# Dense part of a graph layer: where the big weight is turned, where the features are normalised, and how many output buffers there are

## The chip, the cores and the metric

The kernel runs on one core of a Trainium2 chip. The metric is device time in microseconds (us) of that core for one execution of the whole program, from its first to its last instruction and a little around it. Lower is better.

## The reference, cut to what matters

Two graph layers run on 3125 nodes with 64 features, each behind a layer norm and a relu, and each added to its input. The second one, in which all of the change lies, is a graph attention with 8 heads followed by a dense part:

```
feat  = (x @ fc_w.T)                      # 64 -> 8 x 64
alpha = softmax over the edges of a target node of leaky_relu(el[src] + er[dst])
rst   = segment_sum(alpha * feat[src])    # per node 8 x 64 = 512 values
h = batchnorm(rst + gat_bias)             # over the nodes, 512 features
h = relu(h @ w1.T + b1)                   # 512 -> 1024
h = h @ w2.T + b2                         # 1024 -> 64
out = x + batchnorm(h)                    # over the nodes, 64 features
```

## The kernel before, in words

The last two phases matter. Every engine has its own instruction stream, and semaphores order the streams. The streams of one phase stand in one block, at whose end all engines meet.

**`phase_layer1`** (L1551) is the attention. The edges are sorted by target and gathered in 55 groups of 8 tiles of 128 edges (POOL gathers L1626, ACT stores each group and keeps its source logits in the tile `el`, L1645). They are then worked off in five chunks of 16, 14, 12, 8 and 5 groups. For each chunk there is a softmax and then a loop over windows of 8 tiles that sums weighted rows into the accumulator `acc1`. In the softmax (`softmax` on PE, L1692, `segments` on DVE, L1757) PE turns the logits into rows (L1698, L1699), DVE makes running maxima along them (`tensor_tensor_scan`, L1777 and L1778), PE takes their ends (L1704), DVE carries them over, PE turns the maxima back (L1714), ACT takes the exponential (L1638). In the sums PE multiplies gathered rows by a one-hot weight (L1729), at addresses that are read at run time. All of this is one dependent chain of PE and DVE; ACT and the queues are mostly idle by the last chunk.

**`phase_dense1`** (L1925) is the dense part. In order:

- SP issues the loads of fc_w, w2, seven small vectors (three of them `gat_bias`, `bn1_gamma`, `bn1_beta`) and, two buffers at a time, the eight blocks of 128 x 512 of w1 (L1982 to L1994).
- PE waits for all but w1, then turns w1 (8 blocks, L2027), w2 (L2031) and fc_w (L2034); ACT copies each result out of PSUM (L2086, L2088, L2093). Only then comes the rest.
- DVE takes the reciprocals of the softmax sums and scales the accumulators by them in seven pieces (L2131 to L2135). PE turns the scaled accumulators (L2046), ACT copies them (L2102), PE multiplies by fc_w (L2058), and DVE writes `feat`, adds the bias (L2141) and takes the statistics (L2144). The 3136 node columns are handled in 7 chunks of 448.
- The main loop over the 7 chunks: ACT normalises a chunk into the tile `hn` in four pieces (L2110); PE makes the 8 blocks of the hidden layer (L2065), ACT applies relu (L2116), PE multiplies by w2 into `psY` (L2013), DVE adds b2 (L2155).
- DVE takes the statistics of all 7 chunks (L2158), and the scale and shift of the second batch norm follow.
- The output loop has 5 steps: ACT normalises 640 columns (L2121), PE turns them (L2076), DVE adds x (L2167), SP stores (L2001). `yn`, `psZ` and `fin` have one buffer each, and ACT begins a step after DVE has ended the one before (L2123).

Of the kernel before, what the change touches and what calls it, by code (L numbers as in the profile page):

```python
# [1550 lines left out]
def phase_layer1(nc, E, sem):  # L1551
# [11 lines left out]
    with ExitStack() as st:  # L1563
        def tmp(name, shape, dt=F32):
# [5 lines left out]
        el = tmp("el", [P, NT, H])  # L1570
# [40 lines left out]
         s_ends, s_E, s_carry, s_C, s_M, s_Mt, s_sub, s_exp, s_diag, s_f, s_xi, s_lane8) = (sem("y_" + k) for k in names)  # L1611
        hd = E.hg.rearrange("p (t f) -> p t f", f=W)

# [3 lines left out]
        with nc.Block() as block:  # L1617
# [15 lines left out]
            def _(act):  # L1633
# [46 lines left out]
            def _(pe):  # L1680
# [11 lines left out]
                def softmax(c):  # L1692
# [6 lines left out]
                    nc.tensor.transpose(psE[0:Q, 0:P], E.keyD[:, T0:T0 + Q], E.ident[:, :]).then_inc(s_X, 1)  # L1699
                    pe.wait_ge(s_K, c + 1)  # L1700
# [224 lines left out]
def phase_dense1(nc, E, a, out, sem):  # L1925
# [5 lines left out]
    with ExitStack() as st:  # L1931
# [11 lines left out]
        w1s = E.rows1[:, :, :, :].rearrange("p u t f -> p (u t f)")[:, 0:8 * P].rearrange("p (k c) -> p k c", k=2)  # L1943
        w1T = tmp("w1T", [P, 4, FM * P])
# [11 lines left out]
        hn = tmp("hn", [P, 4, CW])  # L1956
# [4 lines left out]
        yn = tmp("yn", [B, QB * P])  # L1961
        fin = tmp("fin", [P, QB, B])
# [3 lines left out]
        psZ = pst("psZ", [P, QB, B])  # L1966
# [4 lines left out]
        s_w1d = [sem("d_w1d0"), sem("d_w1d1")]  # L1971
        s_outd, s_fcz = sem("d_outd"), sem("d_fcz")
        loads = 1 + 1 + 3 + 1 + 3
        ntp = FM + 2 + 4
# [4 lines left out]
        with nc.Block() as block:  # L1979
            @block.sync  # L1980
            def _(sp):
                sp.dma_start(fcs[:, :, :], a["L1_gnn_fc_w"].rearrange("(h o) c -> o h c", h=8)).then_inc(s_in, 16)  # L1982
                sp.dma_start(w2s[:, :, :], a["L1_gnn_w2"].rearrange("o (m p) -> o m p", p=P)).then_inc(s_in, 16)
                for k, v in enumerate(("L1_gnn_gat_bias", "L1_gnn_bn1_gamma", "L1_gnn_bn1_beta")):
# [3 lines left out]
                                 allow_slow_non_contiguous=True).then_inc(s_in, 16)  # L1988
                for k, v in enumerate(("L1_gnn_b2", "L1_gnn_bn2_gamma", "L1_gnn_bn2_beta")):
                    sp.dma_start(c2[:, k:k + 1], col(a[v], B)).then_inc(s_in, 16)  # L1990
                for m in range(FM):
                    if m >= 2:
                        sp.wait_ge(s_tp, m - 1)
                    sp.dma_start(w1s[:, m % 2], a["L1_gnn_w1"][m * P:(m + 1) * P]).then_inc(s_w1d[m % 2], 16)  # L1994
                sp.wait_ge(s_in, 16 * loads)
                sp.sem_inc(s_out, 1)
                full, left = divmod(N, P)
                ov = out[0:full * P].rearrange("(b p) c -> p b c", p=P)
                with sp.Fori(0, nf - 1) as c:
                    sp.wait_ge(s_fin, c + 1)  # L2000
                    sp.dma_start(ov[:, bass.ds(c * QB, QB), :], fin[:, :, :]).then_inc(s_outd, 16)  # L2001
                    sp.wait_ge(s_outd, c * 16 + 16)
                    sp.sem_inc(s_out, 1)
                sp.wait_ge(s_fin, nf)
                sp.dma_start(ov[:, (nf - 1) * QB:full, :], fin[:, 0:full - (nf - 1) * QB]).then_inc(s_outd, 16)
                sp.dma_start(out[full * P:N], fin[0:left, QB - 1]).then_inc(s_outd, 16)
                sp.wait_ge(s_outd, 16 * (nf + 1))
# [9 lines left out]
            def _(pe):  # L2017
                I = E.ident[0:B, 0:B]
                pe.wait_ge(s_in, 16 * loads)
                for m in range(ntp):  # L2020
                    if m >= 4:
                        pe.wait_ge(s_tpc, m - 3)
                    b = pw[m % 4]
                    if m < FM:
                        pe.wait_ge(s_w1d[m % 2], 16 * (m // 2 + 1))
                        for k in range(4):
                            last = nc.tensor.matmul(b[:, k * P:(k + 1) * P], w1s[:, m % 2, k * P:(k + 1) * P], E.ident[:, :],  # L2027
                                                    start=True, stop=True)
                    elif m < FM + 2:
                        for k in range(4):  # L2030
                            last = nc.tensor.matmul(b[:, k * B:(k + 1) * B], w2s[:, (m - FM) * 4 + k], I, start=True, stop=True)  # L2031
                    else:
                        for k in (0, 1):
                            last = nc.tensor.matmul(b[64 * k:64 * k + 64, 64 * k:64 * k + 64], fcs[:, 2 * (m - FM - 2) + k],  # L2034
                                                    I, start=True, stop=True)
                    last.then_inc(s_tp, 1)
                pe.wait_ge(s_tpc, ntp)
# [14 lines left out]
                for c in range(n):  # L2052
# [19 lines left out]
                with pe.Fori(0, nf) as c:  # L2072
                    pe.wait_ge(s_yn, c + 1)
                    pe.sem_inc(s_taken, 1)
                    for j in range(QB):
                        last = nc.tensor.matmul(psZ[:, j], yn[:, j * P:(j + 1) * P], I, start=True, stop=True)  # L2076
# [3 lines left out]
            def _(act):  # L2080
                act.wait_ge(s_fcz, 1)
                for m in range(ntp):
                    act.wait_ge(s_tp, m + 1)
                    b = pw[m % 4]
                    if m < FM:
                        nc.scalar.activation(w1T[:, :, m * P:(m + 1) * P], b.rearrange("p (k c) -> p k c", k=4), ACT.Copy).then_inc(s_tpc, 1)  # L2086
                    elif m < FM + 2:
                        nc.scalar.activation(w2T[:, (m - FM) * 4:(m - FM) * 4 + 4],  # L2088
                                             b[:, 0:4 * B].rearrange("p (k c) -> p k c", k=4), ACT.Copy).then_inc(s_tpc, 1)
                    else:  # L2090
                        for k in (0, 1):
                            q = slice(64 * k, 64 * k + 64)
                            last = nc.scalar.activation(FC[q, m - FM - 2, q], b[q, q], ACT.Copy)  # L2093
                        last.then_inc(s_tpc, 1)
                act.sem_inc(s_rbc, 2)
                for c in range(n):
                    if c >= 2:
                        act.wait_ge(s_R, (c - 1) * 4)
                    for g in range(4):
# [3 lines left out]
                                             ACT.Copy).then_inc(s_rbc, 1)  # L2103
                act.wait_ge(s_sd, 1)
                nc.scalar.activation(sc1[:, :, 0], sc1[:, :, 0], ACT.Sqrt).then_inc(s_sdd, 1)
                act.wait_ge(s_hn1, 1)
                act.sem_inc(s_h, 4)
                with act.Fori(0, n) as c:
                    for k in range(4):
                        last = nc.scalar.activation(hn[:, k], feat[:, k, bass.ds(c * CW, CW)], ACT.Identity,  # L2110
                                                    bias=sc1[:, k, 2:3], scale=sc1[:, k, 1:2])
                    last.then_inc(s_hn, 1)
# [651 lines left out]
```

## Time and profile before

| what | us |
|---|---|
| time, median of 3 runs | 3071.98 (3069.98 to 3073.11) |
| the profiled execution's own time | 3067.57 |
| its span, first to last instruction | 3065.8 |
| last chunk of the attention, from the logits (L1764) to the end of its sums | 2521.71 to 2680.54 |
| dense part, from its first load (L1982) to the end of the span | 2680.82 to 3065.8 |

Times of rows are us from the start of the span. The profile shows five engines: PE (matrix products; PEld is its weight load), DVE, ACT, POOL, and SP, which issues transfers. An instruction written as `out<-in` names the tile it writes and those it reads. One 32-bit product on PE is two instructions in these rows, one transposition (L1698) is one.

### The profile page before, as it was taken

To read this page: it belongs to the slowest core of one execution; us is meant where nothing else is said; L and a number is where in the kernel's file an instruction comes from. 1 tells how busy PE (TensorE), PEld (TensorE's weight loads), DVE (VectorE), ACT (ScalarE), POOL (GpSimd) and SP (SyncE) were. 2 spreads that over 40 slices of the span, in tenths; PEclk is the share of its full clock that TensorE was granted. 3 is DMA by queue.
4 is the path that set the end of the run, shared out by engine and by line. 5 is a ranking of instruction groups with operands and counts; after the bars stand their busy time and mean duration, and the time that the engine had idled before them with its cause. 6 is when DMAs were issued, how large, how long until landed. Compare 5 with 4: busy or idle time off the path is not lost. (4 is left out here: it accounts for less than half of the span.)

```text
span 3065.8 us, 47305 instructions
## 1 busy us (share of the span) xinstructions
PE 1982.9 (65%) x12997; PEld 1368.1 (45%) x12998; DVE 1672.6 (55%) x3692; ACT 551.5 (18%) x1243; POOL 1311.3 (43%) x1330
## 2 busy tenths in 40 slices
PE   7747666665367777774774674433644756988997
PEld 3434333432244444443663663323534645764333
DVE  5667666665366666664886654444355566642001
ACT  4603323322011111111330001000000000022221
POOL 2107777777177777772000000777777730000000
PEclk9975555555576666665555875555555555589998
DMA  9961111111333333332550841653333431210000
GB/s 142 266 173 44 37 39 39 38 41 28 144 102 98 101 101 101 100 99 87 160 160 7 273 144 13 171 136 80 100 84 95 103 60 41 61 33 0 0 0 10
DMA packets 142999, 269.19 MB, mean 88 GB/s; under 512 B 50539, under 2 KB 57459, under 8 KB 142692
## 3 DMA queue, kind: packets, MB, share of 16 engines
q1 hardware_dynamic: 83428, 158.27, 18.5%
q0 software_dynamic: 50944, 90.02, 12.8%
q10 hardware_dynamic: 8576, 20.29, 1.7%
q8 instruction: 24, 0.39, 0.1%
q14 instruction: 27, 0.22, 0.0%
HBM read 176.44 MB, written 93.60 MB: 88 GB/s over the span
## 5 line engine op out<-in xcount | busy, mean ns | idle before, releaser
L1626 POOL DMA_INDIRECT y_g<-table,srcI x440 | 434.9, 989 | 237.1 <-issue 133.6
L920 POOL DMA_INDIRECT by_src<-payS,RS_row x440 | 434.2, 987 | 205.0 <-issue 139.0
L2627 POOL DMA_INDIRECT by_dst<-payD,RD_row x416 | 403.1, 969 | 192.1 <-issue 129.4
L1729 PE MATMUL y_ps<-rows,y_val 128*128 x1248 | 285.7, 420 | 60.9 <-DVE y_val L1862 58.5
L1729 PEld LDWEIGHTS y_ps<-rows,y_val 128*128 128x128 f32 x1248 | 272.0, 330 | 96.0 <-issue 96.0
L846 PE MATMUL psKV<-scratch,ohDT 128*128 x1320 | 180.7, 282 | 77.5 <-DVE payS L894 77.5
L1862 DVE SCALAR_TENSOR_TENSOR y_val<-y_nodes,keyD,y_lg 128x128 f32 x624 | 170.9, 346 | 107.4 <-issue 107.4
L846 PEld LDWEIGHTS psKV<-scratch,ohDT 128*128 128x128 bf16 x1320 | 136.0, 104 | 139.2 <-issue 104.3
L2065 PE MATMUL d_ps<-d_hn,d_w1T 128*128 128x448 f32 x448 | 184.1, 557 | 17.8 <-ACT d_hn L2110 17.8
L1381 POOL MEMSET scratch<- 1x3200 f32 x1 | 2.8, 2757 | 400.9 <-POOLq L1228 400.9
L208 PE MATMUL RS_psP<-RS_ohlo,RS_ohhi 128*128 128x512 f16 x448 | 98.0, 389 | 79.6 <-DVE RS_ohlo L195 79.6
L2155 DVE TENSOR_SCALAR acc<-d_psY,d_c 64x448 f32 x7 | 4.7, 676 | 240.2 <-PE d_psY L2013 240.2
L2065 PEld LDWEIGHTS d_ps<-d_hn,d_w1T 128*128 128x128 f32 x448 | 82.2, 192 | 119.3 <-issue 89.7
L374 PE MATMUL S_hps<-S_hoh 128*64 128x64 bf16 x416 | 32.4, 241 | 156.3 <-DVE S_hoh L360 156.3
L306 DVE TENSOR_TENSOR RS_tmp<-RS_psL,RS_ohlo 128x512 f32<-128x512 f32 x55 | 38.0, 692 | 173.7 <-PE RS_psL L254 167.5
L208 PE MATMUL RD_psP<-RD_ohlo,RD_ohhi 128*128 128x512 f16 (+7 forms) x424 | 109.2, 437 | 22.1 <-DVE RD_ohlo L195 22.1
L1645 ACT ACTIVATE y_el<-y_g 128x64 f32<-128x64 f32 x55 | 14.4, 261 | 568.9 <-DMA y_g<-table,srcI 568.9
L332 PE MATMUL l_psT<-identb,l_oh 128*128 128x128 bf16 x464 | 59.7, 310 | 86.4 <-DVE l_oh L1036 84.0
L1687 PE MATMUL y_psR<-y_er,y_ohT 128*128 x440 | 60.4, 199 | 76.9 <-DVE y_lg L1878 50.0
L208 PEld LDWEIGHTS RS_psP<-RS_ohlo,RS_ohhi 128*128 128x128 f16 x448 | 51.9, 126 | 124.5 <-DVE RS_ohlo L195 89.3
L374 PEld LDWEIGHTS S_hps<-S_hoh 128*64 128x64 bf16 x416 | 25.5, 150 | 183.3 <-DVE S_hoh L360 183.3
L1249 PE MATMUL a_ps<-a_oh,a_val 128*68 128x64 f32 x928 | 79.6, 249 | 35.8 <-issue 26.8
(566 smaller groups left out, 4104.3 us busy)
## 6 DMA issues: line engine op xcount, KB each, us to landing
by_src<-unset POOLq DMA_DIRECT2D x8, 3770.0 KB
l_rows<-by_src SPq DMA_DIRECT2D x58, 520.0 KB, 3.5
a_rows<-by_src SPq DMA_DIRECT2D x58, 520.0 KB, 4.4
rows<-by_dst_h SPq DMA_DIRECT2D x78, 292.0 KB
by_dst_h<-y_g ACTq DMA_DIRECT2D x55, 292.0 KB, 2.3
RS_line<-line_src SPq DMA_DIRECT2D x57, 256.0 KB, 3.3
lineD<-line_dst SPq DMA_DIRECT2D x57, 256.0 KB, 3.5
y_line<-line_dst SPq DMA_DIRECT2D x57, 256.0 KB, 3.5
```

What stands on the lines that cost most here:

```text
L208: nc.tensor.matmul(R.psP[par][:, i:, :], R.ohhi[:, par, i].rearrange("p k c -> p (k c)"), bc(R.ohlo[:, par, i, None, :], [P, GS - i, B]), ...
L332: return nc.tensor.matmul(out, oh.rearrange("p k c -> p (k c)"), E.identb[:, :], start=True, stop=True)
L374: last = nc.tensor.matmul(H.ps[:, :], H.oh[:, q, 0, j], H.oh[:, q, 1, j], start=False, stop=False)
L846: last = nc.tensor.matmul(psKV[:, j], ohDT[:, par, j], E.kv[:, bass.ds(blocks[j], 1), k, :], start=(j % 4 == 0 and k == 0), stop=(j % 4 == ...
L920: nc.gpsimd.indirect_dma_start(out=E.ss_rows, out_offset=bass.IndirectOffsetOnAxis(ap=R.row[:, par, j:j + 1], axis=0), in_=pay[:, par, j, ...
L1249: last = nc.tensor.matmul(psA[:, bass.ds(blocks[j] * B, B)], val[:, u % 2, j], oh[:, u % 2, j], start=False, stop=False)
L1626: nc.gpsimd.indirect_dma_start(out=g[:, par, j, :], out_offset=None, in_=E.table1, in_offset=bass.IndirectOffsetOnAxis(ap=E.srcI[:, i * GS ...
L1687: last_ = nc.tensor.matmul(out[:, j], ohT[:, par, j], er[:, bass.ds(blocks[j], 1), :, :].rearrange("p b k h -> p b (k h)"), start=True, st ...
L1729: nc.tensor.matmul(psA[u][:, bass.ds(at[WIN + j], 1), 0:V], val[:, u, j], rows[:, u, bass.ds(at[j], 1), 0:V], start=False, stop=False)
L1862: last_ = nc.vector.scalar_tensor_tensor(val[:, u, j].rearrange("p (n h) -> p n h", h=H), bc(nodes[:, bass.ds(b * BK, BK)][:, :, None], [P ...
L2065: last = nc.tensor.matmul(ps[m % 4][:, :], w1T[:, k, m * P:(m + 1) * P], hn[:, k], start=(k == 0), stop=(k == 3))
L2627: nc.gpsimd.indirect_dma_start(out=E.sd_rows, out_offset=bass.IndirectOffsetOnAxis(ap=R.row[:, par, j:j + 1], axis=0), in_=pay[:, par, j, ...
```

## The change

1. The turning of w1 moves from the head of the dense part into the softmax of the last attention chunk: PE turns the eight blocks between its first transposition and the wait for DVE's scans. ACT issues the loads of w1 on its own queue and copies the results. The tile `w1T` is now made before the attention and shares its memory with `el`.
2. At the head of the dense part only fc_w is turned. w2 is loaded last and turned after the features. DVE waits for the small vectors before its first reciprocal step.
3. The features are normalised in place, in `feat`, and a chunk ahead: after each of the first four relus of a chunk ACT normalises a quarter of the next chunk. PE reads `feat` at an address that depends on the loop counter.
4. The statistics of the second batch norm are taken chunk by chunk in the main loop.
5. `yn`, `psZ` and `fin` get two buffers each, and the output loop is written out without a loop instruction.

```diff
 def phase_layer1(nc, E, a, sem):
-        el = tmp("el", [P, NT, H])
+        FM = a["L1_gnn_w1"].shape[0] // P
+        el = E.w1T[:, :, :].rearrange("p k c -> p (k c)")[:, 0:NT * H].rearrange("p (t h) -> p t h", h=H)
+        w1s = tmp("w1s", [P, 2, 4 * P])
...
+        def weight_bank(m):
+            return psA[m // 2 % 2][:, m % 2 * 4:m % 2 * 4 + 4, :]
...   (ACT, after the 55 groups)
+                def load(m):
+                    if m >= 2:
+                        act.wait_ge(s_w1t, m - 1)
+                    act.dma_start(w1s[:, m % 2], a["L1_gnn_w1"][m * P:(m + 1) * P]).then_inc(s_w1d[m % 2], 16)
+                load(0)
+                load(1)
+                act.wait_ge(s_lg, NCH)
+                for m in range(FM):
+                    act.wait_ge(s_w1t, m + 1)
+                    if m + 2 < FM:
+                        load(m + 2)
+                    nc.scalar.activation(E.w1T[:, :, m * P:(m + 1) * P], weight_bank(m), ACT.Copy).then_inc(s_w1c, 1)
                 rescale(NCH - 1)
...   (PE, in softmax, behind the transpositions of L1698 and L1699)
+                    if c == NCH - 1:
+                        pe.wait_ge(s_acc, UW + done[c])
+                        for m in range(FM):
+                            pe.wait_ge(s_w1d[m % 2], 16 * (m // 2 + 1))
+                            if m >= 4:
+                                pe.wait_ge(s_w1c, m - 3)
+                            for k in range(4):
+                                last_ = nc.tensor.transpose(weight_bank(m)[:, k], w1s[:, m % 2, k * P:(k + 1) * P], E.ident[:, :])
+                            last_.then_inc(s_w1t, 1)
+                        pe.wait_ge(s_w1c, FM)
                     pe.wait_ge(s_K, c + 1)
...   (dense part: SP issues fc_w, the seven small vectors, then w2; no w1)
...   (PE, head)
-                pe.wait_ge(s_in, 16 * loads)
-                for m in range(ntp):    # w1, w2 and fc_w
+                pe.wait_ge(s_fcs, 16)
+                for m in range(4):      # fc_w alone
...   (PE, after the features; ACT copies both halves before the square root of L2105)
+                pe.wait_ge(s_w2, 16)
+                for m in (0, 1):
+                    for k in range(4):
+                        last = nc.tensor.matmul(pw[2 + m][:, k * B:(k + 1) * B], w2s[:, m * 4 + k], I, start=True, stop=True)
+                    last.then_inc(s_tp, 1)
+                pe.wait_ge(s_tpc, 6)
...   (PE, main loop, still a loop instruction)
-                            last = nc.tensor.matmul(ps[m % 4][:, :], w1T[:, k, m * P:(m + 1) * P], hn[:, k],
+                            last = nc.tensor.matmul(ps[m % 4][:, :], w1T[:, k, m * P:(m + 1) * P], feat[:, k, bass.ds(c * CW, CW)],
...   (ACT, main loop)
+                def normalised(c, k):
+                    v = feat[:, k, bass.ds(c * CW, CW)]
+                    return nc.scalar.activation(v, v, ACT.Identity, bias=sc1[:, k, 2:3], scale=sc1[:, k, 1:2])
+                def chunk(c, more):
                     for m in range(FM):
                         act.wait_ge(s_h2, c * FM + m + 1)
                         act.wait_ge(s_Y, c * FM + m + 1)
                         nc.scalar.activation(h2[:, m % 2], ps[m % 4][:, :], ACT.Relu, bias=bb1[:, m:m + 1]).then_inc(s_h, 1)
+                        if more and m < 4:
+                            last = normalised(c + 1, m)
+                            if m == 3:
+                                last.then_inc(s_hn, 1)
...   (DVE, head)
                 dve.sem_inc(s_fcz, 1)
+                dve.wait_ge(s_in, 16 * loads)
...   (DVE, main loop: the statistics move into it)
+                    dve.wait_ge(s_y, c + 2)
                     last = nc.vector.bn_stats(st2[:, c], yT[:, c * CW:c * CW + edge[c]])
...   (output loop; PE: c >= 2 waits for s_fin c - 1, ACT: for s_Z c - 1)
-                    nc.vector.tensor_tensor(fin[:, :, :], psZ[:, :, :], E.x1[:, bass.ds(c * QB, QB), :],
+                    if c >= 2:
+                        dve.wait_ge(s_outd[c % 2], 16 * (c // 2))
+                    nc.vector.tensor_tensor(fin[:, c % 2], psZ[c % 2], E.x1[:, c * QB:(c + 1) * QB, :],
                                             ALU.add).then_inc(s_fin, 1)
```

## Rows read from the trace of the kernel before

**Rows 1.** Chain of work that ended last, head of the dense part: start, length, what.

```profile
2685.89 0.60 SPq L1990
...
2689.59 3.71 PE d_ps L2027 x16
2693.31 2.58 DMA rows<-in_L_gnn_w
...
2701.05 2.87 DMA rows<-in_L_gnn_w
...
2709.70 13.53 PE d_ps L2046 x220
```

**Rows 2.** Timeline of the same head: start, length, engine, line, operation, operands, count, [idle before].

```profile
2681.63 0.34 DVE L2131 TENSOR_SCALAR d_rec<-acc 128x196 f32<-128x196 f32 x1
...
2683.42 13.64 DVE L2135 TENSOR_TENSOR acc<-acc,d_rec 128x1792 f32<-128x1792 f32 x7
...
2705.12 2.22 PE L2031 MATMUL d_ps<-ident,d_w2s 64*128 64x64 f32 x16
2705.22 0.60 ACT L2086 ACTIVATE d_w1T<-d_ps 128x512 f32<-128x512 f32 x1 [1.50 <-PE d_ps L2027]
...
2707.27 1.12 PE L2034 MATMUL d_ps<-ident,d_fcs 64*64 64x64 f32 x16
```

**Rows 3.** Transfers from L1982 on: KB each, median us from issue to landing.

```profile
d_fcs<-in_L_gnn_fc_w SPq DMA_DIRECT2D x1, 128.0 KB, 2.7
...
d_c<-in_L_gnn_bn_beta SPq DMA_DIRECT2D x1, 0.2 KB, 2.3
```

**Rows 4.** Timeline of the softmax of the last chunk.

```profile
2524.46 0.42 PE L1699 MATMUL y_psE<-ident,keyD 128*40 128x128 f32 x1
...
2532.46 0.29 PE L1704 MATMUL y_psE<-ident,y_up 40*8 40x40 f32 x2 [7.57 <-DVE y_down L1778]
```

**Rows 5.** Timeline of PE, softmax of the first chunk, whose transpositions are 128 x 128.

```profile
2087.76 1.95 PE L1698 MATMUL y_psX<-ident,y_lg 128*128 128x128 f32 x8 [47.23 <-DVE y_lg L1765]
```

**Rows 6.** Timeline, end of the features and first batch norm.

```profile
2777.67 1.28 ACT L2105 ACT_TABLE_LOAD   x1
...
2785.01 1.02 PE L2058 MATMUL d_ps<-d_aT,d_FC 128*128 128x448 f32 x2 [0.21 <-DVE d_feat L2141]
...
2789.30 0.21 ACT L2105 ACTIVATE d_sc<-d_sc 128x4 f32<-128x4 f32 x1 [10.35 <-DVE d_sc L2173]
```

**Rows 7.** Timeline, one passage of the main loop from chunk to chunk.

```profile
2827.62 2.70 ACT L2110 ACTIVATE d_hn<-d_feat,d_sc 128x448 f32 x4
...
2830.45 4.77 PE L2065 MATMUL d_ps<-d_hn,d_w1T 128*128 128x448 f32 x12 [1.72 <-ACT d_hn L2110]
```

**Rows 8.** Chain of work, one block in the loop, and the tail.

```profile
2819.74 3.20 PE d_ps L2065 x8
2822.95 0.90 PE d_psY L2013 x2
...
3035.27 3.78 DVE d_st L2158 x7
...
3040.83 0.93 ACT d_yn L2121
...
3062.15 0.49 DVE d_fin L2167
```

**Rows 9.** Timeline, weight loads of one output step.

```profile
3041.86 2.21 PEld L2076 LDWEIGHTS d_psZ<-ident,d_yn 64*128 64x128 f32 x10 [8.22 <-issue]
```

**Rows 10.** Stretches: busy us of PE, PEld, DVE, ACT, POOL; granted clock (1.00 is 2.4 GHz), DMA share, GB/s.

```profile
2620.00:2680.00 60.00, 56.76 (x270) 49.26 (x270) 37.69 (x118) 0.00 (x0) 0.00 (x0) 0.50 0.22 60
2707.00:2713.00 6.00, 4.68 (x74) 4.37 (x75) 0.00 (x0) 2.67 (x10) 0.00 (x0) 0.50 0.00 0
3042.00:3062.00 20.00, 11.70 (x50) 10.88 (x50) 1.97 (x4) 3.68 (x4) 0.00 (x0) 0.50 0.15 33
```

**Rows 11.** Timeline of PE, products with run-time addresses (L1729).

```profile
2675.87 3.68 PE L1729 MATMUL y_ps<-rows,y_val 128*128 x16
```

More of the change, by code:

```diff
@@ L2071, in _ @@
                 pe.wait_ge(s_bn2, 1)
-                with pe.Fori(0, nf) as c:
+                for c in range(nf):
                     pe.wait_ge(s_yn, c + 1)
-                    pe.sem_inc(s_taken, 1)
+                    if c >= 2:
+                        pe.wait_ge(s_fin, c - 1)
                     for j in range(QB):
-                        last = nc.tensor.matmul(psZ[:, j], yn[:, j * P:(j + 1) * P], I, start=True, stop=True)
+                        last = nc.tensor.matmul(psZ[c % 2][:, j], yn[:, c % 2, j * P:(j + 1) * P], I, start=True, stop=True)
                     last.then_inc(s_Z, 1)
@@ L2081, in _ @@
                 act.wait_ge(s_fcz, 1)
-                for m in range(ntp):
+                for m in range(4):
                     act.wait_ge(s_tp, m + 1)
[L2084 to L2094, printed above, removed]
+                    for k in (0, 1):
+                        q = slice(64 * k, 64 * k + 64)
+                        last = nc.scalar.activation(FC[q, m, q], pw[m][q, q], ACT.Copy)
+                    last.then_inc(s_tpc, 1)
                 act.sem_inc(s_rbc, 2)
@@ L2103, in _ @@
                                              ACT.Copy).then_inc(s_rbc, 1)
+                for m in (0, 1):
+                    act.wait_ge(s_tp, 5 + m)
+                    nc.scalar.activation(w2T[:, m * 4:m * 4 + 4], pw[2 + m][:, 0:4 * B].rearrange("p (k c) -> p k c", k=4),
+                                         ACT.Copy).then_inc(s_tpc, 1)
                 act.wait_ge(s_sd, 1)
                 nc.scalar.activation(sc1[:, :, 0], sc1[:, :, 0], ACT.Sqrt).then_inc(s_sdd, 1)
+                act.wait_ge(s_in, 16 * loads)
                 act.wait_ge(s_hn1, 1)
                 act.sem_inc(s_h, 4)
[L2108 to L2112, printed above, removed]
+                def normalised(c, k):
+                    v = feat[:, k, bass.ds(c * CW, CW)]
+                    return nc.scalar.activation(v, v, ACT.Identity, bias=sc1[:, k, 2:3], scale=sc1[:, k, 1:2])
+                def chunk(c, more):
                     for m in range(FM):
@@ L2116, in _ @@
                         nc.scalar.activation(h2[:, m % 2], ps[m % 4][:, :], ACT.Relu, bias=bb1[:, m:m + 1]).then_inc(s_h, 1)
+                        if more and m < 4:
+                            last = normalised(c + 1, m)
+                            if m == 3:
+                                last.then_inc(s_hn, 1)
+                for k in range(4):
+                    last = normalised(0, k)
+                last.then_inc(s_hn, 1)
+                with act.Fori(0, n - 1) as c:
+                    chunk(c, True)
+                chunk(n - 1, False)
                 act.wait_ge(s_sd, 2)
@@ L2119, in _ @@
                 act.wait_ge(s_bn2, 1)
-                with act.Fori(0, nf) as c:
-                    nc.scalar.activation(yn[:, :], yT[:, bass.ds(c * (QB * P), QB * P)], ACT.Identity, bias=sc2[:, 2:3],
+                for c in range(nf):
+                    if c >= 2:
+                        act.wait_ge(s_Z, c - 1)
+                    nc.scalar.activation(yn[:, c % 2], yT[:, c * QB * P:(c + 1) * QB * P], ACT.Identity, bias=sc2[:, 2:3],
                                          scale=sc2[:, 1:2]).then_inc(s_yn, 1)
-                    act.wait_ge(s_fin, c + 1)
             @block.vector
@@ L2739, in build @@
             E.acc1 = sb1("acc1", [P, E.NK + WIN, B + 1], F32)
-            phase_layer1(nc, E, sem)
+            E.w1T = sb1("w1T", [P, 4, a["L1_gnn_w1"].shape[0]], F32)
+            phase_layer1(nc, E, a, sem)
             phase_dense1(nc, E, a, out, sem)
```

75 lines of the change are left out of this document (27 added, 48 removed).

## The prediction

> **What bounds the kernel now.** I read the chain of work that ended last first, because the dense part is one chain from its first load to the last store and everything in it that is late makes the end late. In its head the reader is to see SP issuing nine loads one after the other and then a sawtooth: PE turns a block of w1, waits 2.58 to 2.87 us for the next two, turns again [rows 1]. The useful work, turning the accumulators (L2046), starts only at 2709.70. The timeline of the same stretch shows that DVE had begun its part at 2681.63 [rows 2]: so the head waits for weights, not for data. Next I read the timeline of the last softmax, where the weights are to go: PE ends its transpositions at 2524.88 and sits idle until DVE's scans end, 2532.46 [rows 4]. Then the main loop: PE is the bound, 3.20 + 0.90 = 4.10 us a block [rows 8], except between chunks, where it idles 1.72 us for ACT's normalising [rows 7]. Last the tail: DVE's statistics, 3.78 us in a row, then five output steps from 3040.83 to 3062.64 in which no two engines work at once [rows 8]. The stretches give the granted clock, which stands at 0.50 of 2.4 GHz (that is 1.2 GHz) in the sums and in the output steps [rows 10].
>
> **The head (change 1 and 2), a gain.** Without w1 and w2, three conditions hold PE's first turning of accumulators. fc_w lands 2.7 us after its issue at 2680.82 [rows 3], so 2683.5; its 16 products take 1.12 us [rows 2] and eight small copies by ACT end by about 2687. That is hidden behind DVE, which now waits for the seven small vectors. The last of them was issued at 2685.89 [rows 1] and lands 2.3 us later [rows 3]; w2's issue, some 0.7 us, moves behind it, so 2687.5. Queued behind this wait on DVE are the reciprocal and the seven scalings, and PE waits for the first scaling. From L2131's start to the end of that scaling it took 2683.42 + 13.64/7 - 2681.63 = 3.74 us [rows 2]. With 0.1 for semaphores PE starts at 2691.35 in place of 2709.70: **-18.35**. Bounds: if the vectors land only when PE first ran before, 2689.59 [rows 1], it is -16.3; if they come 0.7 us earlier without w2's traffic, -19. The remaining scalings now run beside PE's turning, 13.64 us of DVE work against PE's 13.53 before DVE gets its first features [rows 1, 2], and PE's first product with fc_w comes behind that too, so they stay covered by 2 us and more; without that cover the first features would wait those. The turning began at clock 0.50 before too [rows 10], so a cold start is already in its time.
>
> **The softmax (change 1), a loss.** The loads of blocks 0 and 1 go out behind the last gather, while the sums before still run, and are hidden there. A transposition of 128 x 128 took at most 1.95/8 = 0.24 us [rows 5], a block of four so 1.0 with its tail. From 2524.88 blocks 0 and 1 end at 2525.9 and 2526.8. Then the sawtooth moves with the weights: a buffer is free only when its block is turned, and the next load needs 2.58 to 2.87 us plus up to 0.14 of issue [rows 1]; I take 2.8. Three rounds of 2.8 + 1.0 bring block 6 to 2537.3, block 7 to 2538.2; the last copy takes 0.60 [rows 2] and a semaphore 0.1, so PE goes on at 2538.9, not 2532.46 [rows 4]: **+6.4**. All of DVE's carrying waits behind it, so it lands in the end time in full. Bounds +4.4 (2.6 a round, faster clock) to +8.4 (3.5 a round, since ACT both issues and copies).
>
> **w2 after the features, a small loss.** PE ends the features at 2786.03 [rows 6]; 16 products of 2.22 us [rows 2] and ACT's second copy, about 0.4 by L2086's 0.60 for twice the columns [rows 2], end at 2788.9. The table for the square root, 1.28 us, was loaded at 2777.67 while ACT idled [rows 6]. If it follows the copies it ends at 2790.2 and the square root starts 0.9 us later than 2789.30 [rows 6]: **+0.9**. Bounds 0 (the load stays ahead of the copies) and +2.6 (PE's clock has fallen and the products take twice as long). Next in that place: the row shows 1.28 us for the load and nothing queued close behind it, since 10.35 us of waiting follow [rows 6]. The Trainium skill (ScalarE: Activation LUTs, section "What ACT_TABLE_LOAD costs") gives the same 1.28 us and adds a drain of 1.38 us to each switch; no run here shows that drain. By it the term would be +2.3 and the sum 1.4 us worse.
>
> **Between chunks (change 3), a gain.** Six passages with 1.72 us of idle PE [rows 7]. ACT's quarters, 2.70/4 = 0.7 us [rows 7], fit beside one relu into a block of 4.10 us [rows 8], so the next chunk is ready four blocks early. What is late next is PE itself, which still waits for the last relu before its second product; I leave 0.1 us a passage for that and the branch: 6 x 1.6 = **-9.6**. Bounds -10.3 and -7.8 (0.4 us of branch laid bare). The first chunk's normalising stays. PE's address is now computed at run time; in the sums, products with run-time addresses took 3.68 us for 16 [rows 11], and those of w1 with fixed ones 3.71 [rows 1], so I take nothing.
>
> **Statistics in the loop (change 4), a gain.** Six of seven, 6 x 3.78/7 [rows 8] = **-3.2**; they go where DVE idles for PE, eight blocks of 4.10 us a chunk.
>
> **Output steps (change 5), a gain.** PE becomes the bound: 2.21 us of weight loads a step [rows 9], 5 x 2.21 = 11.05, after 1.06 to the first product [rows 8, 9], then 0.2 of hops, 0.49 for DVE [rows 8] and 0.3 for waits: 13.1 us against 3062.64 - 3040.83 = 21.8: **-8.7**. ACT's 0.93 and DVE's 0.49 [rows 8] are hidden by PE. A store must land before its buffer is written again two steps, 4.4 us, later; the nearest row is a load, 2.7 [rows 3], and with DVE's 0.49 it fits. If the stores took 5 us the gain would be -6.5; if PE got its full clock -10.7 (below).
>
> **Sum.** -18.35 + 6.4 + 0.9 - 9.6 - 3.2 - 8.7 = -32.6 us. The profiled execution took 3067.57, so 3035.0 by its own time. It stands 4.4 us below the median of the runs, 3071.98; against that the sum gives 3039.5.
>
> **The rivals.**
> - *The clock rises in the output steps.* PE then works without a pause for 11 us. The same shape took 2.22/16 = 0.14 us an instruction when w2 was turned [rows 2], against 0.22 now [rows 9]. After two steps PE would need 1.4 us a step, and the store's landing, about 3.4 us for two, binds: 2 us more gain, 3037.5. Against it: in the sums PE was busy 56.76 of 60 us and stayed at 0.50 [rows 10]. The Trainium skill (TensorE: Matmul & The Clock Gate, "The HAM clock gate") says that sustained activity releases the clock; the sums do not agree with that, and the rule is why this case has a chance. 0.17.
> - *The loads in the softmax are slower than the sawtooth was,* because one engine now waits, issues and copies in turn. At 4.5 us a round, +5: 3044.5. For it: in-order ACT; against it: its copy of 0.60 is shorter than a block. 0.12.
> - *The passages between chunks stay,* because the branch and the address arithmetic take what the normalising took: 9.6 us less gain, 3049. For it: nothing shows PE's branch uncovered; against it: ACT's own branch takes less than 0.6 us, as L2110 starts right behind the last relu [rows 7]. 0.06.
> - *Slower than before: a product with a run-time moving address is dearer in the main loop,* where 448 instructions run at 3.20/8 = 0.40 us each [rows 8]. It decides from 32.6/448 = 0.073 us each on; at 0.1 us the time is 3084. Against it: rows 11 beside rows 1. 0.03.
> - *Nothing measurable,* if the small vectors come some 14 us late and the softmax loses as much again: 3068. 0.02.
>
> **How the numbers follow.** The forecast itself has 0.60. Its bounds add up to -38.8 and -22.8, that is 3033 to 3049; they will hardly all fall to one side. 3032 to 3048 holds nearly all of that, the risen clock and the slow loads; the other rivals, 0.11 together, lie outside. Measurement tells about 0.2%, 6 us, from no change. Faster 0.60 + 0.17 + 0.12 + 0.06 = 0.95, same 0.02, slower 0.03.
>
> **What would show each step.** L2046 starting about 12 us earlier than before (18.35 less 6.4) and DVE's L2131 starting at the landing of the vectors; three gaps of about 2.8 us between blocks of transposed w1 and L1704 some 14 us behind L1699; the square root's table load behind w2's copies; L2065 without the 1.72 us; one L2158 behind the last chunk; L2076 back to back. The prediction is wrong if the products of L2065 come slower than 0.40 us apart, if the vectors take over 5 us to land, or if the gain of one stage comes back as a wait in the next.

## The result, and the profile after

| | before | after |
|---|---|---|
| median (lowest to highest) | 3072.55 (3069.98 to 3074.01) | 3034.29 (3031.06 to 3036.59) |
| ratio after / before, 95% interval | | 0.9887 (0.9874 to 0.9899) |
| the profiled execution's own time / span | 3067.57 / 3065.8 | 3031.06 / 3029.3 |

The median of before is now that of four runs, 3072.55. The changed kernel is 38.3 us faster by the medians, and 36.5 by the two profiled executions; forecast were 32.5 and 32.6. I read the trace of after by stages, from one event that both kernels have to the next, beginning at the logits of the last chunk (DVE L1764 before, L1795 after; 2521.7 and 2518.9).

| stage, us | before | after | difference | forecast |
|---|---|---|---|---|
| last logits to the first of PE's ends (L1704, now L1735) | 10.75 | 17.70 | +6.95 | +6.4 |
| first dense load (L1982, now L2010) to the start of turning the accumulators (L2046, now L2056) | 28.88 | 11.15 | -17.73 | -18.35 |
| from there to the square root (L2105, now L2119) | 79.6 | 80.0 | +0.4 | +0.9 |
| first product of the main loop (L2065, now L2081) to DVE's last addition of b2 (L2155, now L2184) | 241.06 | 230.52 | -10.54 | -9.6 |
| from there to the first output step (L2121, now L2150) | 6.27 | 2.94 | -3.33 | -3.2 |
| output steps, to the last DVE addition | 21.81 | 12.44 | -9.37 | -8.7 |
| last logits to the end of the span | 544.1 | 510.4 | -33.7 | -32.6 |

The six differences add up to -33.6. Of the 36.5 us between the two profiled executions another 2.8 lie ahead of the last logits (2521.71 - 2518.88).

The softmax of the last chunk, by the timeline of after (start, length, engine, line, operation, operands, count, [idle before]):

```profile
2518.88 0.49 DVE L1795 TENSOR_TENSOR y_lg<-y_lg,w1T 128x320 f32<-128x320 f32 x1
...
2521.64 0.42 PE L1720 MATMUL y_psE<-ident,keyD 128*40 128x128 f32 x1
2521.85 1.74 PE L1728 MATMUL y_ps<-ident,y_w1s 128*128 128x128 f32 x8
...
2525.72 1.50 PE L1728 MATMUL y_ps<-ident,y_w1s 128*128 128x128 f32 x8 [2.12 <-DMA y_w1s<-in_L_gnn_w]
2529.31 2.20 PE L1728 MATMUL y_ps<-ident,y_w1s 128*128 128x128 f32 x8 [2.09 <-DMA y_w1s<-in_L_gnn_w]
2533.22 1.11 PE L1728 MATMUL y_ps<-ident,y_w1s 128*128 128x128 f32 x4 [1.70 <-DMA y_w1s<-in_L_gnn_w]
...
2535.93 0.60 ACT L1668 ACTIVATE w1T<-y_ps 128x512 f32<-128x512 f32 x1 [0.96 <-PE y_ps L1728]
2536.58 0.30 PE L1735 MATMUL y_psE<-ident,y_up 40*8 40x40 f32 x2 [0.69 <-ACT w1T L1668]
2537.32 0.31 DVE L1820 COPY y_ends<-y_psE 8x160 f32<-8x160 f32 x1 [7.52 <-PE y_psE L1735]
```

These rows answer to [rows 4]. The first two blocks are in place and are turned at once. Then each pair waits for its load, and the pairs start 3.87, 3.59 and 3.91 us apart, where the prediction had rounds of 3.8. L1735 comes 14.94 us behind L1720; before, L1704 came 8.00 behind L1699. The last row shows that the loss lies open on the chain: DVE has idled 7.52 us there, where it idled 0.56 at the same place before the change (L1789).

The head, by the timeline of after; these rows answer to [rows 1, 2]:

```profile
2684.93 0.65 SPq L2010 DMA_DIRECT2D d_fcs<-in_L_gnn_fc_w  x1
...
2688.15 1.87 ACT L2103 ACTIVATE d_FC<-d_ps 64x64 f32<-64x64 f32 x8 [139.21 <-PE d_ps L2044]
2689.20 1.25 SPq L2017 DMA_DIRECT2D d_c<-in_L_gnn_bn_beta  x1
2692.17 0.34 DVE L2160 TENSOR_SCALAR d_rec<-acc 128x196 f32<-128x196 f32 x1 [6.58 <-DMA d_c<-in_L_gnn_bn_beta]
...
2696.08 10.18 PE L2056 MATMUL d_ps<-ident,acc 128*64 128x64 f32 x167 [7.40 <-DVE acc L2164]
```

fc_w is turned and copied out by 2690.02. What PE waits 7.40 us for is DVE, and DVE waits 6.58 us for the last of the small vectors.

The end of the features, by the timeline of after, in answer to [rows 6]:

```profile
2772.36 2.00 PE L2072 MATMUL d_ps<-ident,d_w2s 64*128 64x64 f32 x16
2774.39 0.38 ACT L2116 ACTIVATE d_w2T<-d_ps 128x256 f32<-128x256 f32 x1 [0.51 <-PE d_ps L2072]
2774.79 1.28 ACT L2119 ACT_TABLE_LOAD   x1
2775.49 0.17 DVE L2202 TENSOR_SCALAR d_sc<-d_mv 128x4 f32<-128x4 f32 x1
2776.08 0.21 ACT L2119 ACTIVATE d_sc<-d_sc 128x4 f32<-128x4 f32 x1
```

DVE has its variances ready at 2775.66, and the square root starts at 2776.08, right behind the table load: 0.42 us are lost.

The main loop and the tail, by the chain of work of after, in answer to [rows 7, 8]:

```profile
2780.23 9.19 PE d_ps L2081 x16
...
2815.70 6.21 PE d_ps L2081 x16
...
2846.51 1.69 PE d_psY L2035 x4
2848.20 6.21 PE d_ps L2081 x16
2854.41 0.90 PE d_psY L2035 x2
2855.31 3.21 PE d_ps L2081 x8
...
3010.75 0.69 DVE acc L2184
...
3011.46 0.62 DVE d_st L2186
...
3013.69 0.93 ACT rows L2150
...
3014.75 2.31 PE d_psZ L2093 x10
3017.07 2.13 PE d_ps L2093 x10
...
3025.64 0.49 DVE d_fin L2196
```

A block is 3.20 or 3.21 us and 0.90, as before. A chunk begins where the one before it ends (2846.51 + 1.69 = 2848.20), with no ACT between, and takes 32.50 us (2815.70 to 2848.20). Before, the chunk that starts at 2830.45 in [rows 7] took 34.28 us, by the timeline of PE at the start of the next:

```profile
2864.73 1.76 PE L2065 MATMUL d_ps<-d_hn,d_w1T 128*128 128x448 f32 x4 [1.71 <-ACT d_hn L2110]
```

Only one chunk's statistics, 0.62, stand behind the loop, and the output steps follow one another on PE alone.

### The profile page after: what moved, and what is told of

Its sections match the earlier page's. It is cut to its first block and busy times, and to the rows that moved or that the text cites. A ratio compares the mean times of both kernels' runs of the same rounds, so it can differ in the third digit from the quotient of the medians.

```text
span 3029.3 us, 47141 instructions
## 1 busy us (share of the span) xinstructions
PE 1972.5 (65%) x12965; PEld 1360.3 (45%) x12966; DVE 1669.8 (55%) x3692; ACT 552.9 (18%) x1243; POOL 1310.7 (43%) x1330
## 5 line engine op out<-in xcount | busy, mean ns | idle before, releaser
L2081 PE MATMUL d_ps<-d_feat,w1T 128*128 x448 | 184.4, 558 | 5.9 <-ACT d_feat L2126 5.9
L374 PE MATMUL S_hps<-S_hoh 128*64 128x64 bf16 x416 | 32.5, 241 | 156.3 <-DVE S_hoh L360 156.3
L2081 PEld LDWEIGHTS d_ps<-d_feat,w1T 128*128 128x128 f32 x448 | 82.3, 192 | 106.6 <-issue 77.0
L2184 DVE TENSOR_SCALAR acc<-d_psY,d_c 64x448 f32<-64x448 f32 x7 | 4.7, 675 | 225.7 <-PE d_psY L2035 225.7
L1652 ACT ACTIVATE w1T<-y_g 128x64 f32<-128x64 f32 x55 | 14.4, 261 | 566.9 <-DMA y_g<-table,srcI 566.9
L1036 DVE TENSOR_TENSOR l_oh<-iotab,l_rows 128x1024 bf16<-128x1024 bf16 x58 | 71.1, 1225 | 57.2 <-DMA l_rows<-by_src 57.1
```

The lines of the kernel that those rows point to most:

```text
L1036: nc.vector.tensor_tensor(oh[:, u % 2], bc(E.iotab[:, None, None, :], [P, GS, 2, B]), bc(rows[:, u, :, 2 * B + 1][:, :, None, None], [P, G ...
```

## The experiments

Nine kernels ran, eight of them variants of the changed one. Theory A is the prediction's account of each stage; the rivals are in the expectations. The table gives each kernel's median beside the kernel before on the same chip, the ratio with its interval, and by its trace the time from the last logits to the end of the span (544.1 before, 510.4 after).

| kernel | us | before there | ratio (95%) | last logits to end |
|---|---|---|---|---|
| late_wait | 3025.72 | 3064.18 | 0.9871 (0.9855 to 0.9888) | 504.0 |
| eight_places | 3021.69 | 3064.18 | 0.9864 (0.9847 to 0.9880) | 501.7 |
| w1_back | 3037.65 | 3064.18 | 0.9918 (0.9902 to 0.9935) | 517.5 |
| unrolled | 3030.20 | 3064.18 | 0.9891 (0.9874 to 0.9907) | 508.5 |
| filler | 3052.56 | 3094.68 | 0.9872 (0.9849 to 0.9894) | 506.5 |
| not_ahead | 3068.95 | 3094.68 | 0.9925 (0.9904 to 0.9946) | 521.9 |
| late_eight | 3044.56 | 3094.68 | 0.9848 (0.9827 to 0.9868) | 497.1 |
| best | 3038.18 | 3092.32 | 0.9820 (0.9806 to 0.9833) | 491.3 |
| changed_again | 3057.41 | 3092.32 | 0.9890 (0.9875 to 0.9905) | 509.6 |

The kernel before took 3064 us on one chip and 3092 on another, so times of different groups are not set against each other. Where the interval of a ratio is wider than the effect, the stage in the trace decides. How well a stage repeats is shown by changed_again, the changed kernel in a second trace: softmax 18.37 us, head 10.51, main loop 229.54, output steps 12.49, where after has 17.70, 11.15, 230.52 and 12.44. So a difference under 1 us in one of the first three is not told from chance. The statistics (change 4), the output buffers (change 5) and the new place of w2 have no run that undoes them; they rest on the traces alone, and the output buffers are not separated there from the loop that was written out.

**late_wait: is it the small vectors that set the head?** DVE's wait for them moves behind the scalings.

```diff
                 dve.sem_inc(s_fcz, 1)
-                dve.wait_ge(s_in, 16 * loads)
...
                 dve.sem_inc(s_Rw, 2)
+                dve.wait_ge(s_in, 16 * loads)
                 for c in range(n):
```

> The changed kernel, with DVE's wait for the seven small vectors behind its seven scalings instead of ahead of its first reciprocal step. In the changed kernel DVE idled 6.58 us for them and PE turned the first accumulators 11.15 us after the first load of the dense part was issued. Theory A (every stage lies on one chain, so what a stage gives or takes shows in the end): DVE's first scaling ends 3.75 us after its start, about 4.5 us after the first load; fc_w's turning and ACT's eight copies end about 5.1 us after it, and become what PE waits for. PE starts 5.2 us after the first load, 6.0 us earlier than in the changed kernel, and the kernel takes 6 us less: 3028. Rival B: the vectors are needed anyway for the first feature and DVE, which then has the scalings behind it, waits for them there: the start moves by 6 us but the first product with fc_w is read late and less than 2 us of it are left, 3033.

The timeline of late_wait, same stretch as the head above:

```profile
2686.09 0.65 SPq L2010 DMA_DIRECT2D d_fcs<-in_L_gnn_fc_w  x1
...
2686.89 0.34 DVE L2159 TENSOR_SCALAR d_rec<-acc 128x196 f32<-128x196 f32 x1
...
2689.25 1.87 ACT L2103 ACTIVATE d_FC<-d_ps 64x64 f32<-64x64 f32 x8 [139.12 <-PE d_ps L2044]
...
2691.17 9.06 PE L2056 MATMUL d_ps<-ident,acc 128*64 128x64 f32 x148 [1.39 <-ACT d_FC L2103]
```

DVE starts 0.80 us behind the first load instead of 7.24, and PE 5.08 behind it instead of 11.15. Now ACT's eight copies of fc_w are what PE waits for (2689.25 + 1.87 = 2691.12). From there to the square root it is 80.1 us, 80.0 after, so nothing comes back as a later wait, which was rival B. So the small vectors set the head of the changed kernel, and 6.1 us of it was to be had (5.4 against changed_again). The whole stretch is 6.4 us shorter than after; by the medians late_wait is 4.5 faster than unrolled, which ran beside it.

**eight_places: is the loss in the softmax the loads or the transpositions?** Each block of w1 gets a place of its own, in tiles that are idle by then, so that all loads are issued without waiting for a buffer; the 32 transpositions stay.

```diff
-                        act.wait_ge(s_w1t, m - 1)
-                    act.dma_start(w1s[:, m % 2], a["L1_gnn_w1"][m * P:(m + 1) * P]).then_inc(s_w1d[m % 2], 16)
+                    act.dma_start(place(m), a["L1_gnn_w1"][m * P:(m + 1) * P]).then_inc(s_w1d[0], 16)
...
-                            pe.wait_ge(s_w1d[m % 2], 16 * (m // 2 + 1))
+                            pe.wait_ge(s_w1d[0], 16 * FM)
```

> The changed kernel, with all eight blocks of w1 loaded ahead of the last softmax (two in their own buffers, two in the dead one-hot tile, four in the dead gather tile), so that PE turns them without a load between. In the changed kernel PE came back to the ends of the scans 17.70 us after the logits began, 10.75 before the change: 6.95 us late. Theory A (the delay is the three rounds of loads): 8 blocks of 0.87 us and one copy of 0.6 fit almost into DVE's scans, PE is late by 0 to 0.8 us and the kernel takes 6 to 7 us less than the changed one, about 3028. Rival B (the delay is PE's transpositions and ACT's copies themselves): PE is still 4 us late or more, and the kernel takes at most 3 us less.

The timeline of eight_places, softmax of the last chunk:

```profile
2519.78 1.92 PE L1731 MATMUL y_ps<-ident,y_w1s 128*128 128x128 f32 x8
...
2522.44 1.91 PE L1731 MATMUL y_ps<-ident,y_g 128*128 128x128 f32 x16
...
2527.56 0.23 PE L1738 MATMUL y_psE<-ident,y_up 40*8 40x40 f32 x2 [3.21 <-DVE y_down L1812]
```

All 32 transpositions are done by 2524.35, and PE then waits 3.21 us for DVE's scans, where it waited 7.57 before [rows 4]. The stage from the last logits to the first of PE's ends is 10.75 us, as before the change; after has 17.70. The +6.95 was the two buffers' loads, all of it; turning w1 in this place costs nothing where the weights are there. From the last logits to the end it is 8.7 us less than after, more than the 6 to 7 expected, because head and main loop are those of changed_again (10.51 and 229.55).

**w1_back: what is the move worth in all?** w1 goes back to the head of the dense part; fc_w, w2 and the vectors stay as changed.

```diff
                 pe.wait_ge(s_fcs, 16)
...  (PE, ahead of it, and with it SP's loads and ACT's copies)
+                for m in range(FM):
+                    pe.wait_ge(s_w1d[m % 2], 16 * (m // 2 + 1))
+                    for k in range(4):
+                        last = nc.tensor.transpose(pw[m % 4][:, k * P:(k + 1) * P], w1s[:, m % 2, k * P:(k + 1) * P], E.ident[:, :])
```

> The changed kernel with the first part alone undone: w1 is loaded by SP and turned by PE at the head of the dense part, in two buffers, as transpositions; w2, the wait of DVE, the normalising ahead, the statistics and the output buffers stay as changed. Theory A: the softmax gets back 6.95 us, and at the head PE turns the accumulators some 25 us after the first load and not 11.15, because the sawtooth of loads (8 blocks, about 2 us each, from 7 us after the first load) and fc_w behind it come first: 14 us more there, 7 us more in all, about 3041. Rival B: most of the 17.7 us at the head came from w2 and fc_w and from DVE's part, not from w1: the kernel takes no more time than the changed one, or less, since the softmax is free of w1.

The head, by the timeline of w1_back from 2674 to 2704:

```profile
2675.40 0.64 SPq L1988 DMA_DIRECT2D d_fcs<-in_L_gnn_fc_w  x1
...
2701.43 2.86 PE L2046 MATMUL d_ps<-ident,acc 128*64 128x64 f32 x44 [1.39 <-ACT d_FC L2096]
```

The softmax is 10.75 us again (6.95 less than after) and the head 26.03 (14.9 more). From the last logits to the end it is 517.5, 7.1 longer than after and 7.9 longer than changed_again; and by the medians it is 7.5 slower than unrolled, which ran beside it and whose rows are those of the changed kernel (below). So the move of w1 is worth 7 to 8 us, not the head's 17.7: the softmax takes 6.95 of its 14.9 back, and the rest of the head's gain, 2.85, comes without it.

**unrolled: what do the run-time address and the loop's branch cost on PE?** The main loop of PE is written out, with fixed addresses.

```diff
-                with pe.Fori(0, n) as c:
+                for c in range(n):
...
-   feat[:, k, bass.ds(c * CW, CW)],
+   feat[:, k, c * CW:(c + 1) * CW],
```

> The changed kernel, with PE's main loop over the seven chunks written out, so that the address of the features is fixed and there is no branch. Theory A (a run-time address and the branch cost PE nothing, since both are dealt with while it multiplies): a block stays at 4.10 us and a chunk at 32.50, no difference, within 1 us. Rival B (the sequencer's arithmetic or the branch shows between chunks or before products): 0.35 us of every block, 4.10 against 3.75 for ten products of 0.375, or a part of it, goes, up to 56 x 0.35 = 19.6 us less.

The chain of unrolled, a block and the passage to the next chunk:

```profile
2875.55 3.20 PE d_ps L2081 x8
2878.76 1.69 PE d_psY L2035 x4
2880.45 6.21 PE d_ps L2081 x16
```

The rows are those of after: 3.20 + 0.90 a block, 1.69 + 6.21 across the passage, 32.50 us a chunk. The main loop takes 229.55 us, 229.54 in changed_again. The address and the branch cost nothing that these rows show, so the rival "dearer products" and the rival "passages stay" have no ground here.

**not_ahead: is it the chunk ahead that closes the passages?** The normalising stays in place in `feat`, but at each chunk's end.

```diff
-                        if more and m < 4:
-                            last = normalised(c + 1, m)
...
                     chunk(c, True)
+                    for k in range(4):
+                        last = normalised(c + 1, k)
+                    last.then_inc(s_hn, 1)
```

> The changed kernel with the normalising ahead alone undone: ACT normalises a chunk in place behind the last relu of the chunk before, as it did into its own tile before the change; all else stays as changed. Theory A (PE's idle time between chunks is the whole gain of this part): a chunk takes 34.28 us again and not 32.50, six passages, 10.5 us more, 3045. Rival B (a part of the gain came from the missing tile and from writing in place, or from the order of ACT): a difference of less than 8 us.

The chain of not_ahead, a passage in the middle and the products behind the last one:

```profile
2805.39 8.37 PE d_ps L2081 x16
...
2908.35 2.06 ACT d_feat L2126 x3
2910.64 6.28 PE d_ps L2081 x16
...
2945.03 6.28 PE d_ps L2081 x16
...
3013.80 7.97 PE d_ps L2081 x16
```

ACT is back on the chain, and a chunk takes 34.39 us (2910.64 to 2945.03), against 32.50 after and 34.28 before. The loop is 12.2 us longer than after's. Six passages of 1.89 make 11.3; the first 16 products of the loop took 8.37 us instead of 9.19 in after, which takes 0.8 off; and the 16 behind the last passage took 7.97 instead of 6.28, which adds 1.7. There the granted clock was 0.65 (the stretch 3013.8 to 3016.0), after 1.00 in the loop; why this passage alone, of the six, is not shown. From the last logits to the end it is 11.5 us longer than after, 10.5 expected, so rival B with its 8 is out.

**filler: what would the higher clock give?** Products that nobody reads keep PE busy, ten in the gap ahead of the main loop and seven ahead of the output steps, where PE would wait for the batch norms.

```diff
+                def filler(count):
+                    for i in range(count):
+                        nc.tensor.matmul(psZ[0].rearrange("p b c -> p (b c)"), E.ident[:, :], w1T[:, i % 4, 0:QB * B], start=True, stop=True)
...  (behind the last product that turns w2)
+                filler(10)
...  (ahead of the output loop)
+                filler(7)
```

> The changed kernel, with products added on PE whose result nobody reads (weights: the unit matrix, moving: 320 columns of the turned w1, into the bank of the first output step before its first use): ten behind w2's turning, while DVE and ACT work out the first batch norm, and seven behind the main loop, while they work out the second. In the changed kernel PE idles there for 5.88 and 4.04 us, the granted clock falls to 0.50, the main loop starts with 16 products in 9.19 us where a later chunk takes 6.21, and the output steps run at 0.50 with 2.13 us each. Theory A (the clock at which these stages start is set by what PE did before): at 1.00 the main loop starts some 2.7 us faster, and the first two or three output steps take 1.4 us each until the clock falls or the stores bind: 4 to 5 us less in all, 3029. Rival B (the output steps and the start are held by loads of weights and semaphores, not by the clock): no difference over 0.5 us in either stage, or a loss where the added products run over.

The stretches of after and then of filler, around the output steps, with the columns of [rows 10]:

```profile
3011.00:3014.70 3.70, 0.00 (x0) 0.00 (x0) 2.12 (x8) 1.21 (x3) 0.00 (x0) 1.00 0.00 0
...
3017.00:3026.00 9.00, 8.60 (x41) 8.41 (x40) 2.33 (x5) 2.76 (x3) 0.00 (x0) 0.50 0.33 73
```

```profile
3037.60:3041.00 3.40, 3.36 (x30) 3.36 (x30) 0.98 (x2) 2.54 (x3) 0.00 (x0) 1.00 0.15 33
3041.00:3045.40 4.40, 4.40 (x23) 4.26 (x22) 0.98 (x2) 0.93 (x2) 0.00 (x0) 0.53 0.42 90
```

And filler's chain over the same steps:

```profile
3037.64 1.30 PE d_psZ L2100 x10
...
3040.05 1.22 PE d_psZ L2100 x10
3041.27 2.04 PE d_ps L2100 x10
3043.31 2.15 PE d_psZ L2100 x10
```

In after, PE had idled 4.04 us when its output steps began, and worked them at 0.50. In filler it had idled 0.08 us, and the first three steps ran at 1.00 in 1.30, 1.12 and 1.22 us; then the clock fell, to 0.53 in the second stretch, though PE was busy 3.36 of 3.40 and 4.40 of 4.40 us, and the last two took 2.04 and 2.15. The output stage, counted here to the start of the last addition, is 8.9 us instead of 12.0. With steps that short DVE's third addition waited 1.18 us for a store to land and the fourth 2.30, as the rival on the clock foresaw. In the first gap ten products were too many: they took 7.25 us and held the main loop up by 1.8, while its first 16 products fell from 9.19 us to 6.18. In the seven other traces whose main loop begins without filler those products took 8.2 to 8.8 us, so 2.0 to 2.6 of the 3.0 is the filler's. In all filler is 3.9 us shorter than after and 3.1 shorter than changed_again, under the 4 to 5 expected.

**late_eight and best: do the gains add?** late_eight joins the edits of late_wait and eight_places. best adds the filler products to it, six in the first gap instead of ten. changed_again is the changed kernel beside best on the same chip.

> The changed kernel with both the eight blocks of w1 loaded ahead (the softmax at 11.0 us, 7 less) and DVE's wait behind its scalings (PE's first accumulators 5.1 us after the first load, 6.1 less). Theory A (one chain, the two add up): 13 us less than the changed kernel and 46 less than the kernel before, a ratio to it of 0.985. Rival B (what one takes off, the other finds hidden): the ratio stays at that of the eight places alone, 0.9864, or of the late wait alone, 0.9871; in the trace one of the two stages is back at its old length.

> The changed kernel with what the runs so far point to: w1's eight blocks loaded ahead, DVE's wait behind the scalings, and unread products on PE in the two gaps, six in the first (ten took 7.25 us and delayed the main loop by 1.8, six take 4.4 and end before the first features are normalised) and seven in the second. Theory A (the stages add up): softmax 11.1, head 5.2, main loop 227.5 with its start no later, output steps 8.9: 7.0 + 6.0 + 2.7 + 3.0 = 18.7 us less than the changed kernel, from the last logits on 491.5 us against 510.4 there and 544.1 before. Rival B (the unread products fall in the way of the shorter stages, or the clock falls again before the main loop): less than 14 us.

> The changed kernel once more, beside the one above on the same chip. Theory A (the change is worth the sum of its stages, 33.7 us in the trace, and the further 2.8 us between the two traces lie ahead of the changed code and are chance): 33 to 34 us less than the kernel before, a ratio of 0.989, with the stages from the last logits on as in the first trace within 1 us. Rival B (the change shortens something ahead of the last softmax too): 36 us or more less, 0.988, and the last logits begin earlier than in the kernel before on the same chip.

late_eight has the softmax at 10.74 and the head at 5.22 us at once: they add. (The expectations' 11.0 and 11.1 count to a later product of the same line.) It is 13.3 us shorter than after, forecast 13. The timeline of best at the start of its main loop:

```profile
2793.45 6.28 PE L2090 MATMUL d_ps<-d_feat,w1T 128*128 x16 [1.84 <-ACT d_feat L2136]
```

Six filler products end 1.84 us before the features are ready, so they hold nothing up, and the granted clock is still 1.00 for the first 16 products (2793.4 to 2799.7). The output stage, again to the start of the last addition, is 8.5 us. From the last logits to the end best takes 491.3 us, expected 491.5. It takes 3038.18 us beside 3057.41 for the changed kernel and 3092.32 for the one before: it gains 54.1 us where the change gained 34.9, and by its ratio and by the trace it is the fastest of all that ran.

## Why the prediction was right

The measured 3034.29 lies in the range, 5.2 us below the forecast. The mechanism of every step was as predicted, and so was every sign. That the sum is out by only 1.1 us is in part luck: head and softmax came out 0.6 us worse each, the other four 2.2 better together. By its terms:

- **The head**, -17.73 for -18.35. What is late next was named rightly, the small vectors, and late_wait shows it. The 0.6 that is missing is in their landing: the issue of the last took 1.25 us in place of the 0.60 of [rows 1], and DVE went on 2.97 us after it began, not 2.3 as in [rows 3]. From DVE's start to PE's it was 3.91 us, forecast 3.84. In the second trace, changed_again, the last issue took 0.60 us and DVE went on 2.33 after it began, and the head is 10.51, a gain of 18.37: the 0.6 belongs to the one trace. The term was right, but DVE's wait need not stand where the change put it, which costs 5.4 to 6.1 us of the head.
- **The softmax**, +6.95 for +6.4, by the sawtooth that the prediction moved with the weights; shown by eight_places, where it is gone with the waits for buffers. The rival with slow loads (+5 more) didn't come: rounds were 3.6 to 3.9 us.
- **w2 after the features**, +0.4 for +0.9. The order was as forecast, copies, table load, square root. But PE began the 16 products at 2772.36, beside DVE's last statistics, and they took 2.00 us, not 2.22, so the copies ended at 2774.77, before DVE's variances, and only the last 0.4 us of the table load stood behind them. The prediction's sum was also 0.25 too long by its own addends: 2786.03 + 2.22 + 0.4 is 2788.65, not 2788.9, which makes the term +0.6; and products of twice the length would have made its upper bound +3.1, not +2.6. The Trainium skill (ScalarE: Activation LUTs, section "What ACT_TABLE_LOAD costs") agrees on the load, 1.28 us; its drain of 1.38 us doesn't show, since the load began 0.02 us after the last copy and the square root started at 2776.08, 0.01 us after the load's end. By the Trainium skill's figures the term would have been an estimated +2.3.
- **Between chunks**, -10.54 for the whole loop, for -9.6. A chunk fell from 34.28 to 32.50 us, 1.78 six times, 10.7 in all, less a start that was slower: the first 16 products took 9.19 us, 8.95 before. That slower start belongs to the one trace: in changed_again it took 8.21, and the loop gained 11.5. The 0.1 us a passage that I had left for the last relu and the branch was not needed, and unrolled shows the branch at nothing. not_ahead shows that it is the chunk ahead, not the place, that brings the gain.
- **Statistics**, -3.33 for -3.2, by the trace alone.
- **Output steps**, -9.37 for -8.7. PE bound them, at 2.13 us a step instead of the 2.25 that its weight loads [rows 9] and hops gave, and the 0.3 for waits fell away. The rival "the clock rises" didn't come: 8.60 of 9 us busy, at 0.50. Its price was too low, 2 us forecast and 3.0 measured in filler, and in filler it came with PE at work ahead of the steps.

The Trainium skill (TensorE: Matmul & The Clock Gate, "The HAM clock gate") lets sustained activity release the clock. The output steps of after, busy 8.60 of 9 us at 0.50, do not agree with that, as the sums before did not, and neither does filler's fall from 1.00 to 0.53 with PE at work throughout. The turning of the accumulators in after does agree: 0.60 in the 6 us from 2696, PE busy 5.92, and 1.00 in the next 6, PE busy 6.00. What sets the two kinds of work apart is not shown.

The 5.2 us between forecast and median are these: 1.1 from the terms (-33.7 for -32.6); 2.8 ahead of the last logits; and 1.2 because after's profiled execution lies 3.2 us below its median, where I had taken the 4.4 of the kernel before. The last logits' start lay between 2516.3 and 2520.7 in the four kernels of the first group and between 2542.7 and 2545.2 in the other two groups, with no tie to the edits, so I take the 2.8 as chance; that is argued, not shown. changed_again speaks for it: its stages are 34.5 us shorter than those of before (544.1 - 509.6), and its median, beside the kernel before on the same chip, 34.9. That is a little over the 33 to 34 expected and under rival B's 36; no trace shows where the last logits begin in the kernel before on that chip, so that part of rival B stays open.

## What to carry to other kernels

Work that is moved into idle time takes its loads along: here the transpositions were free in their new place and the two buffers were not, so count the buffers there before the instructions. When a wait for a group of loads is added, put it in front of the first instruction that reads them, since everything behind it on its engine waits too. And take the price of a passage from a whole period, the start of one chunk to the start of the next (34.28 to 32.50), and not from the idle time alone (1.72): what runs slower behind the pause counts too, as behind the last passage of not_ahead, where 16 products took 7.97 us instead of 6.28.

## What the runs showed of the hardware that I had not expected

- The clock rose for a short stretch in the softmax of after and fell again. PE had worked without a pause from 2519.95 to 2523.59; the granted clock was 0.50 up to 2522, 0.68 from 2522 to 2524, 1.00 from 2524 to 2526, with PE busy 0.28 of the 2 us, and 0.50 from 2529 to 2532, with PE busy 2.20 of the 3; a pair of blocks took 1.50 us in the one neighbourhood and 2.20 in the other.

```profile
2524.00:2526.00 2.00, 0.28 (x2) 0.28 (x3) 1.93 (x8) 0.61 (x2) 0.00 (x0) 1.00 0.79 261
...
2529.00:2532.00 3.00, 2.20 (x8) 1.43 (x8) 0.79 (x8) 0.61 (x2) 0.00 (x0) 0.50 0.29 79
```

- A passage that idles PE can cost more than the idle time: the last of the six of not_ahead added 1.69 us by slower products to the 1.89 of the passage itself.
- A filler product of two instructions took 0.73 us in the first gap of filler (7.25 us for ten) and 0.57 in the second (3.97 for seven). The granted clock was 0.81 from 2800 to 2806, in the first gap, and 1.00 from 3033.5 to 3037.5, in the second.
